# Query features of a linear attention built already transposed, and two row biases moved from VectorE into TensorE products

**Profiler page.** One profiled execution on the slowest core, in us unless ns is written; L12 is line 12 of the kernel. 1 busy time (PEld: TensorE's weight loads), 2 busy tenths in 40 slices (PEclk: granted clock), 3 DMA queues, 4 the chain that ended last, 5 costly groups with the idle time before them and its releaser, 6 DMA issues.

```text
span 4100.7 us, 84211 instructions
## 1 busy us (share of the span) xinstructions
PE 3606.3 (88%) x21046; PEld 1860.0 (45%) x21046; DVE 2558.6 (62%) x6189; ACT 1430.8 (35%) x2670; POOL 2217.5 (54%) x2217
## 2 busy tenths in 40 slices
PE   6299899999999997888888898889889888898999
PEld 2144455544554454434444444444444444444455
DVE  5755555555545544666666766776776676666676
ACT  0243443333333433223233222322323232233676
POOL 1217777777777777555555555555556555542000
PEclk9699999999999998999999999999999999999999
DMA  2211111111211102665665655666566566654353
GB/s 80 87 53 54 44 54 54 54 53 44 64 44 54 54 25 69 192 186 178 182 190 180 199 168 180 197 187 183 175 189 187 176 197 180 188 170 150 126 199 141
DMA packets 244533, 531.85 MB, mean 130 GB/s; under 512 B 78420, under 2 KB 78548, under 8 KB 239512
## 3 DMA queue, kind: packets, MB, share of 16 engines
q0 software_dynamic: 124928, 303.70, 25.6%
q1 hardware_dynamic: 110616, 205.18, 14.5%
q10 hardware_dynamic: 8448, 16.78, 1.1%
HBM read 420.83 MB, written 104.66 MB: 128 GB/s over the span
## 4 chain that ended last, share of the span: by engine, by line
PE 56%; DVE 16%; issue 15%; ACT 5%; DMA 3%; DVEq 3%; SPq 2%; POOL 1%; ACTq 0%; POOLq 0%
PE ps L1425 33%; PE ps L1519 6%; PE ps L1607 4%; PE ps L1757 3%; PE ps L1693 3%; DMA arena<-h_d,slots 2%; DVE arena L1153 2%; PE ps L1495 1%; DVE slots L1042 1%; DVE nmax L1099 1%; PE ps L1508 1%; POOL arena L640 1%; PE ps L1701 1%; DVEq L1153 1%; PE ps L1442 1%
## 5 line engine op out<-in xcount | busy, mean ns | idle before, releaser
L640 POOL DMA_INDIRECT arena<-h_d,slots x1152 | 1169.6, 1015 | 950.1 <-PE ps L1607 661.5
L632 POOL DMA_INDIRECT slots_d<-edge x1024 | 1006.5, 983 | 467.1 <-issue 333.4
L1607 PE MATMUL ps<-arena 128*64 128x512 f16 x3456 | 497.5, 398 | 95.5 <-DVE arena L1153 57.3
L1164 DVE SCALAR_TENSOR_TENSOR arena<-arena,keep,ps 128x512 f32<-128x512 f32 x576 | 427.7, 743 | 215.0 <-PE ps L1607 132.1
L752 ACT ACTIVATE arena<-ps,nmax 128x256 f32<-128x256 f32 x512 | 214.5, 470 | 730.3 <-DVE nmax L1262 730.3
L1425 PE MATMUL ps<-arena 128*128 128x512 f16 x1536 | 358.6, 388 | 30.4 <-ACT arena L721 28.9
L1425 PE MATMUL ps<-arena,w_s 128*128 128x512 f16 x1536 | 353.6, 389 | 27.0 <-DVE arena L1316 27.0
L1153 DVE SCALAR_TENSOR_TENSOR arena<-lane_ids,slots 128x128 f16<-128x128 f32 x1156 | 352.4, 346 | 0.2 <-DVE slots L1328 0.2
L1425 PE MATMUL ps<-w_s,arena 128*128 128x512 f16 x1536 | 342.4, 380 | 1.2 <-DVE arena L1316 1.2
L1693 PE MATMUL ps<-kv,arena 128*128 128x65 f32 x2048 | 275.6, 278 | 54.8 <-DVE arena L1255 54.5
L1607 PEld LDWEIGHTS ps<-arena 128*64 128x64 f16 x3456 | 153.0, 110 | 359.1 <-issue 177.4
(11 more groups left out here) (217 smaller groups left out, 5073.0 us busy)
## 6 DMA issues: line engine op xcount, KB each, us to landing
arena<-h_d,slots POOLq DMA_INDIRECT x1152
arena<-qT_d SPq DMA_DIRECT2D x17, 1024.0 KB, 7.0
arena<-xn_d SPq DMA_DIRECT2D x17, 1024.0 KB, 5.8
agg_d<-arena SPq DMA_DIRECT2D x129, 128.0 KB
arena<-in_x SPq DMA_DIRECT2D x16, 1024.0 KB
xn_d<-arena SPq DMA_DIRECT2D x16, 1024.0 KB, 4.5
qT_d<-arena SPq DMA_DIRECT2D x16, 1024.0 KB
h_d<-arena SPq DMA_DIRECT2D x16, 1024.0 KB
```

Of the source, the lines that this page charges most:

```text
L632: pool.indirect_dma_start(out=slots_d, out_offset=bass.IndirectOffsetOnAxis(ap=addr[:, c:c + 1], axis=0), in_=rec[:, c, :], in_offset=None ...
L640: pool.indirect_dma_start(out=ring[:, gr % GS, t, :], out_offset=None, in_=h_d, in_offset=bass.IndirectOffsetOnAxis(ap=slots[:, gr * GT + ...
L1164: vec.scalar_tensor_tensor(acc[:, k % AR, :], acc[:, (k - 1) % AR, :], keep[:, bass.ds(s, 1)], ps[:, SEG0 + k % 2, :], ALU.mult, ALU.add). ...
L1607: ins = mm(ps[u * LANES:(u + 1) * LANES, SEG0 + k % 2, :], oh[:, k % 2 * SUP + u, p, :], ring[:, gr % GS, k % GSUP * SUP + u, q * D:(q + 1 ...
```

**Old kernel.**

- time, median of 3 runs: 4110.66 us
- profiled execution: its own time, span: 4102.89 us, 4100.7 us
- busy: PE, PE weight load: 3606.3 us (88%), 1860.0 us (45%)
- busy: DVE, ACT, GpSimd: 2558.6 us (62%), 1430.8 us (35%), 2217.5 us (54%)
- chain that ended last: PE 56%, DVE 16%, issue 15%, ACT 5%, DMA 3%
- granted TensorE clock, mean: 0.957

**Computes.**

```python
def softmax_kernel(x, pmat):                      # 64 -> 256 features, per head
    xp = jnp.einsum('bhnd,df->bhnf', x, pmat)
    xp = xp - jnp.max(xp, axis=-1, keepdims=True)
    return jnp.exp(xp) / math.sqrt(pmat.shape[-1])
...
q_prime = softmax_kernel(q, Pmat); k_prime = softmax_kernel(k, Pmat)
kv = jnp.einsum('bhnf,bhne->bhfe', k_prime, v)
k_sum = jnp.sum(k_prime, axis=2) + 1e-06
z = 1.0 / jnp.einsum('bhnf,bhf->bhn', q_prime, k_sum)[..., None]
attn = jnp.einsum('bhnf,bhfe->bhne', q_prime, kv) * z
x = x + attn @ Wproj + bproj
h2 = layernorm(x, g2, be2)
return x + jax.nn.gelu(h2 @ W1 + b1, approximate=False) @ W2 + b2
...
xn = _layernorm(x)
x = x + gnn(xn, src, dst, edge_weight) + mix(xn)   # mix is the block above, 8 heads of 64
x = x + ffn(_layernorm(x))
```

**Change tried.** In phase B the features of the query are no longer made with rows on the partitions and then transposed. A first product of the high halves alone gives the maxima; the negated maxima (scaled by 1/64, f16) are transposed by a small product, copied to `maxT`, and added inside the accumulation by a product with the selector `sel`. The features themselves come out transposed, 128 features by 512 rows, from products that contract over 64 rows of the array, one head in each half of the array, into two banks. The exponential writes `qpT` directly. Attention then goes head pair by head pair over all 512 rows, not tile by tile; the division is one operation of 512 elements per pair. The biases of the projection and of the down product start their accumulations as products of two rows (high and low half); the additions of `brow` on VectorE are gone. The layer norm is done for the four tiles together, after all of the projection. The order on the engines and the places of the segment sums are new.

```diff
--- before.py
+++ after.py
...
+    mm = []
+    for t in range(NT):
+        mm += [("e", PAIRS * t + h) for h in range(PAIRS)]
+        if not first and t < NT - 1:
+            mm.append(("down", t))
+    feature = lambda *units: [("f", 2 * u + e) for u in units for e in range(2)]
+    mm += feature(0, 1, 2, 3, 4) + [("a", 0)] + feature(5, 6) + [("a", 1)] + feature(7) + [("a", 2), ("a", 3)] + some("proj")
+    if not first:
+        mm.append(("down", NT - 1))
+    return order_of(mm + some("up", JB))
...
+SEG_FULL = (2, 1, 2, 1, 2, 1, 2, 1, 1, 1, 1, 1, 1, 1, 1, 1, 2, 2, 2, 2) + (1,) * (KB + JB)
...
+        bias_rows = sb("bias_rows", [98, D], F16)
+        bv2, fb2r, bprojr, b2r = (bias_rows[32 * r:32 * r + 2, :] for r in range(4))
+        minus = sb("minus", [98, P], F16)
...
+            def feature_exp(i, u):
+                h, fe = divmod(u, 4)
+                if h >= 2 and not fe:
+                    hold(act, att_full, i * PAIRS + (h - 1))
+                act.wait_ge(mm_full, mm_b(i, ("f", u)))
+                a.activation(qpT[h % 2][:, fe, :], bank_b(i, ("f", u)), ACT.Exp).then_inc(exp_made, 1)
+
+            def att_high(i, h):
+                act.wait_ge(mm_full, mm_b(i, ("a", h)))
+                a.activation(attT[:, 0, h, :], bank_b(i, ("a", h)), ACT.Copy).then_inc(hi_made, 1)
+
             def b_chunk(i):
                 first = isinstance(i, int) and i == 0
...
+                for t in range(NT):
+                    act.wait_ge(mt_full, i * NT + (t + 1))
+                    a.activation(maxT[:, t * P:(t + 1) * P], ps[:, TR0 + t % 2, t * P:(t + 1) * P], ACT.Copy)\
+                        .then_inc(mt_made, 1)
+                if not first:
+                    hold(act, lo_made, b_val(i - 1, ("up", JB - 1)))
+                for u in range(FU):
+                    feature_exp(i, u)
+                    if u in (9, 13):
+                        att_high(i, (u - 9) // 4)
+                att_high(i, 2)
+                att_high(i, 3)
...
+            link(vec.tensor_scalar(sel[:, :, :], lane_ids[:, 0:HEADS].unsqueeze(2).broadcast_to([P, HEADS, P]),
+                                   row32[:, 0:1], MAX_SCALE, ALU.is_equal, ALU.mult))
...
+                for t in range(NT):
+                    dve.wait_ge(mm_full, mm_b(i, ("proj", t)))
+                    vec.scalar_tensor_tensor(x1[:, t, :], bank_b(i, ("proj", t)), 1.0 / WS, xnb[:, t, :],
+                                             ALU.mult, ALU.add).then_inc(x1_made, 1)
+                    if t:
+                        rows_stats(t - 1)
+                link(rows_stats(NT - 1))
+                for t in range(NT):
+                    last = vec.bn_aggr(mv[:, t, :], stats[:, t, :])
+                link(last)
+                for p in range(ROOT):
+                    root_part(p)
...
-                row = brow[:, 1, :]
-                link(vec.tensor_tensor(y3, x1[:, NT - 1, :], row, ALU.add))
-                link(vec.tensor_tensor(x1[:, 0:NT - 1, :], x1[:, 0:NT - 1, :],
-                                       row.unsqueeze(1).broadcast_to([P, NT - 1, D]), ALU.add))
...
+                        m = PAIRS * t + h
+                        dve.wait_ge(mm_full, mm_b(i, ("e", m)))
+                        vec.tensor_reduce(nmax[:, m, :], bank_b(i, ("e", m)).rearrange("p (e f) -> p e f", e=2),
                                           X, ALU.max, negate=True).then_inc(max_made, 1)
...
+                    if t >= 2:
+                        hold(dve, mt_full, i * NT + (t - 1))
+                    hold(dve, max_made, i * MS + (CHUNKS * MS + PAIRS * (t + 1)))
+                    vec.tensor_scalar(nm16[:, t % 2, :, 0:HEADS],
+                                      nmax[:, PAIRS * t:PAIRS * (t + 1), :].rearrange("p h e -> p (h e)").unsqueeze(1)
+                                      .broadcast_to([P, 4, HEADS]), 1.0 / MAX_SCALE, None, ALU.mult).then_inc(nm_made, 1)
+                    if t < NT - 1:
+                        fill(f"d{t}")
+                        if not first:
+                            take_down(i - 1, t)
+                    fill(f"m{t}")
+                fill("x")
...
+                def divide(h):
+                    hold(dve, att_full, i * PAIRS + (h + 1))
+                    r = rden[:, h, :].rearrange("p (b x) -> p b x", b=2)
+                    link(vec.reciprocal(r, att_out[:, :, :, DH]))
+                    vec.tensor_tensor(att[:, h % 2, :].rearrange("p (b x e) -> p b x e", b=2, e=DH),
+                                      att_out[:, :, :, 0:DH], r.unsqueeze(3).broadcast_to([P, 2, NT, DH]),
+                                      ALU.mult).then_inc(att_made, 1)
...
+                fill("p")
+                hold(dve, xnb_loaded, i * 16 + 16)
+                if not first:
+                    hold(dve, y_stored, i * 16)
+                norm_rows(i)
+                if not first:
+                    take_down(i - 1, NT - 1)
+                fill("y")
...
-            def down(i, t, bank):
-                mm3(bank, [(both(gT, j, slice(t * P, (t + 1) * P)), both(w2_s, j, al)) for j in range(JB)])\
-                    .then_inc(mm_full, 1)
+            def down(i, t, bank, between=None):
+                mm(bank, minus[96:98, :], b2r, start=True, stop=False)
+                for half in range(2):
+                    for j in range(half * JB // 2, (half + 1) * JB // 2):
+                        for c, (p, q) in enumerate(PARTS):
+                            ins = mm(bank, gT[:, p, j, t * P:(t + 1) * P], w2_s[:, q, j, :], start=False,
+                                     stop=j == JB - 1 and c == len(PARTS) - 1)
+                    if between and not half:
+                        between()
+                ins.then_inc(mm_full, 1)
...
+                def feature(u):
+                    h, f = divmod(u, 2)
+                    banks = take(("f", 2 * u), ("f", 2 * u + 1))
+                    for c, (p, q) in enumerate(PARTS):
+                        for e in range(2):
+                            rows = slice(e * DH, (e + 1) * DH)
+                            mm(banks[e], pbd[rows, p, e * NF + f * P:e * NF + (f + 1) * P], qTb[rows, q, h, :],
+                               start=c == 0, stop=False)
+                    pe.wait_ge(mt_made, i * NT + NT)
+                    for e in range(2):
+                        rows = slice(e * 2 * 32, e * 2 * 32 + 32)
+                        mm(banks[e], sel[rows, 2 * h + e, :], maxT[rows, :], start=False, stop=True).then_inc(mm_full, 1)
+
+                def att_product(h):
+                    pe.wait_ge(exp_made, i * MS + (CHUNKS * MS + 4 * h + 4))
+                    if h:
+                        pe.wait_ge(att_made, i * PAIRS + h)
+                    for t in range(NT):
+                        for e in range(2):
+                            for f in range(2):
+                                ins = mm(att_out[:, t // 2, t % 2 * 2 + e, :], qpT[h % 2][:, 2 * f + e, t * P:(t + 1) * P],
+                                         kv[:, 2 * h + e, f, :], start=f == 0, stop=f == 1)
+                    ins.then_inc(att_full, 1)
...
+                        bank, = take(("e", PAIRS * t + h))
+                        mm(bank, qTb[:, 0, h, t * P:(t + 1) * P], pbd[:, 0, :], start=True, stop=True).then_inc(mm_full, 1)
+                    if t < NT - 1:
                         if not first:
...
+                            if t == 0:
+                                pe.wait_ge(lo_made, b_val(i - 1, ("up", JB - 1)))
+                            down(i - 1, t, take(("down", t))[0], lambda: fill(f"d{t}"))
...
+                    fill(f"m{t}")
+                    pe.wait_ge(nm_made, i * NT + (t + 1))
+                    if t >= 2:
+                        pe.wait_ge(mt_made, i * NT + (t - 1))
+                    mm(ps[:, TR0 + t % 2, t * P:(t + 1) * P], nm16[:, t % 2, :, :].rearrange("p g r -> p (g r)"), ident16,
+                       start=True, stop=True).then_inc(mt_full, 1)
+                fill("x")
+                feature(0)
+                feature(1)
+                fill("f1")
+                feature(2)
+                feature(3)
+                fill("f3")
+                att_product(0)
+                fill("n0")
+                feature(4)
+                fill("f4")
+                att_turn(0)
+                feature(5)
+                fill("f5")
+                att_product(1)
+                fill("n1")
+                feature(6)
+                fill("f6")
+                att_turn(1)
+                feature(7)
+                fill("f7")
+                att_product(2)
+                fill("n2")
+                att_turn(2)
+                att_product(3)
+                fill("n3")
+                att_turn(3)
+                banks = []
+                for t in range(NT):
+                    banks += take(("proj", t))
+                    mm(banks[t], minus[64:66, :], bprojr, start=True, stop=False)
```

(149 more changed lines are left out.)

198 lines of the change are left out of this document (39 added, 159 removed).

**Effect.** The kernel now needs 0.51% more time.

The changed kernel takes 4127.49 us (median of seven runs) against 4107.38 us of the kernel before beside it: ratio 1.0051, 95% interval 1.0031 to 1.0070. It is a little slower; 3960 us was forecast.

A forecast was written before the change was run, and what follows sets the result against it. TensorE was taken to bound phase B: 114 us of its work saved over 16 chunks plus 16 to 40 us less waiting, about 150 us in all, gave 3960 us, with 3875 to 4065 us in 8 of 10 cases.

The forecast's parts named there:

- Transposes and two thirds of the feature products go, half-array products come: Phase B, TensorE per chunk: 10.5 us of transposes and 7.1 us of products go; 64 half- or quarter-array products add 8.2 us.
- the sum: Phase B, TensorE work per chunk, removed against added, bias products included: net 7.1 us saved, 114 us over 16 chunks.
- Eight bias products cost 1.8 us a chunk: Phase B, TensorE: bias products replacing VectorE's additions add 1.8 us a chunk.
- VectorE's additions pay where TensorE waits for masks: Phase B: VectorE loses 2.3 us and about as much again; pays only in TensorE's mask waits, 47.6 us in the stretch.
- Four loose round trips: Phase B: sixteen round trips of maximum, exponential, transpose, copy become four, returning 4 us a chunk of TensorE's 15 idle.
- the joint layer norm: Phase B, before the transposes: TensorE waits some 3 us longer a chunk, where it waited 1 us until now.
- The way it could end slower: Phase B: row halves not overlapping leave 1 us saved a chunk, layer norm and order cost 4: 4160 us; slower 0.10.

**Why the prediction was wrong.**

The main cause: the saving on TensorE came, but the new order makes TensorE wait at new places, and after the longer of these waits it works at the lower clock. Per chunk of 144 us, TensorE's work counted at full clock fell by 5.9 us, its idle time rose by 3.4 us, and the loss to a lower clock rose by 3.4 us, from 4.8 to 8.2. Moving only the down products forward, so that they need not wait for a maximum of their own 128-row tile, took the kernel from 4127 to 4056 us; leaving the waits where they are and filling three of them with products that nobody reads took it to 4057 us.

- *Transposes and two thirds of the feature products go, half-array products come.* Right. The feature half alone, with the biases still added on VectorE, has 8.6 us less work a chunk than the kernel before; the sum gave 17.6 removed, 8.2 for the new products and 0.5 for the transposed maxima, 8.9 net. The row halves do overlap: six half-array products of 512 columns take 0.82 us, 0.14 us each, against 0.22 us for a full one. The Trainium skill's "TensorE: Matmul & The Clock Gate", in "Part 3: Packing small matmuls — row/col tiling", says that products which use only part of the array can run in it at the same time, each in tiles of its own; the trace agrees.
- *Eight bias products cost 1.8 us a chunk.* Mis-sized. They were priced like members of a long row of products. Put into the kernel before by themselves they raised the work by 3.3 us a chunk and the time by 58 us to 4170 us; left out of the changed kernel they gave back 2.8 us of work a chunk and 45 us. In the trace the product after a bias product starts 0.31 to 0.32 us after it, not 0.22, and a bias product behind a full one starts as late, so that it costs about 0.1 us twice.
- *VectorE's additions pay where TensorE waits for masks.* Nothing was gained there: with the biases moved alone, which takes 4.7 us of additions a chunk off VectorE, TensorE's idle time stayed at 15.2 us. So these additions were not what TensorE waited for.
- *Four loose round trips give 4 us of idle time back, the joint layer norm costs 3 us.* This is the step that failed most. The old waits did shrink (the attention products waited 41.8 us for divisions in 12 chunks and now wait for none), and the layer norm cost 2.6 us a chunk more, as feared. But the order of banks was not read: four maximum products before the down product, in a rotation of four banks, let it start only when VectorE has read the first of them. That cost 8.7 us of waiting a chunk; at one chunk start it is 5.8 us, and for 2.9 of these VectorE itself sat idle before its first maximum. With the down products moved forward VectorE's gap was still there, but TensorE worked through it; half of the wait then came back in front of the transposed maxima (76.3 us in 12 chunks instead of 22.0). Net idle rose by 3.4 us where a fall of about 1 was forecast.
- *The clock was not in the sum at all.* In the changed kernel the granted clock of phase B is 0.93, before it 0.96. The drops follow TensorE's waits: after 5.8 us of waiting twelve down products took 5.15 us instead of 2.76, at a granted clock of 0.52, that is nearly all of them at 1.2 instead of 2.4 GHz, and after the 3.6 us at the layer norm six products of a segment sum took 1.49 us instead of 0.84, at 0.50. With the three waits filled the clock was 0.99 and the loss 0.8 us a chunk. The same page of the Trainium skill says, in the rules of "Why this matters for your kernels", that idle gaps between bursts of products bring the half rate back; the trace agrees.
- *The way it could end slower* was named as row halves that do not overlap, together with the layer norm and the order. The halves overlap. Of the rest the order was the larger part (8.7 us of waiting a chunk against 2.6 more at the layer norm), and the lower clock behind the waits cost as much again as the added idle time, 3.4 us a chunk each.

The two halves do not share the blame evenly. The feature half alone takes 4066 us, 0.9% faster than before, in spite of its waits; the bias half alone is 1.5% slower. What was not tried is a kernel with the biases on VectorE and the down products moved forward together.

What stays open: why the changed kernel without any bias work is 16 us behind the one with the additions on VectorE, where the bias half alone loses what it loses ahead of the loop (24 us between the two traces), and why VectorE comes late at the start of a chunk.

**What to carry to other kernels.**

When operations are reordered around a rotation of PSUM banks, follow for each product which earlier use its bank must be freed of, and by which engine: a product that was independent can become the follower of the slowest reader. Count a wait of TensorE by what follows it as well, since the work behind waits of 3.6 and 5.8 us ran at 1.2 GHz here, and over a chunk this cost as much as the added waiting itself. Work on an engine that is not waited for can be free, and moved to the engine that sets the pace it costs its whole price: here the biases were cheaper on VectorE than as small products.

**What the runs showed of the hardware.**

- Where a full product and one of two rows follow each other, the second starts later than in a row of equal products, whichever comes first. In the changed kernel, at full clock:

```profile
2326.95 0.38 PE L1721 MATMUL ps<-bias_rows,minus 2*128 2x512 f16 x1
2327.27 2.12 PE L1726 MATMUL ps<-wproj_s,arena 128*128 128x512 f16 x9
2329.32 0.39 PE L1721 MATMUL ps<-bias_rows,minus 2*128 2x512 f16 x1
...
2338.77 5.35 PE L1598 MATMUL ps<-w_s,arena 128*128 128x512 f16 x24
2344.06 1.49 PE L1588 MATMUL ps<-arena 128*64 128x512 f16 x12
```

The full products start 0.32 us after the product of two rows. From the first of nine full ones to the product behind them it is 2.05 us, from the first of 24 it is 5.29: 15 more take 3.24 us, 0.216 each, which leaves 0.32 us behind the last one, whether a product of two rows or one of a segment sum follows. A product of two rows between full ones so costs about 0.42 us, eight of them about 3.4, close to the 2.8 and 3.3 us measured.

- Products on the two halves of the array's rows overlap, six in 0.82 us, and so do the two of 32 rows behind them:

```profile
2300.32 0.82 PE L1648 MATMUL ps<-arena,pbd 64*128 64x512 f16 x6
2301.07 0.39 PE L1653 MATMUL ps<-arena 32*128 32x512 f16 x2
2301.39 0.84 PE L1588 MATMUL ps<-arena 128*64 128x512 f16 x6
```

- VectorE's first operation of a loop body came late with nothing to wait for: 2.7 to 3.4 us in the changed kernel's trace, marked "issue", at 12 of 12 chunk starts (35.4 us), and 1.6 us at one start of the kernel before (2239.20 us). At each of the 12 a packet of 8192 bytes on an instruction queue starts 1.9 us before that operation. The Trainium skill's "Runtime: NRT & Kernel Launch", section "Instruction fetch mechanics", says that a taken branch to a target that is not loaded stalls until it is fetched; the packets fit that, but no run here separates it from other causes.
